# One compare for a group's five columns of windows, and one step for two counters

## What was changed

The five half-precision compares of `windows_of`, each with a single-precision scalar for each partition, become one tensor-tensor compare over all five columns. For it, a new operation first makes a half-precision copy of the first slots, clamped to +-2000 and written twice side by side, and a new semaphore, `pre_near`, holds the compare until that copy is written. The counter of slots at each partition is kept with its sign turned (`SBACK`) beside the first slots, so that one subtraction moves both; the reader of the counter subtracts where it added. The three operands of the compare are laid out in pairs, as those of the one-hot compare are.

```diff
-        SBASE = at(27692, 1)
...
-        PRE = at(27716, WT, F32, WP)
+
+        SLOTS = at(21456, WT + 1)
+        PRE, SBACK = SLOTS[0:WP, 0:WT], SLOTS[:, WT:WT + 1]
+        PREH = at(21480, 2 * WT, F16, WP).rearrange("p (t k) -> p t k", k=2)
...
-            dve.tensor_copy(SBASE, PCOL)
+            dve.tensor_scalar(SBACK, PCOL, -1.0, None, ALU.mult)
...
-                for t in range(WT):
-                    i = dve.tensor_scalar(CMP[:, t, :], IOW[0:WP, 0:GS], PRE[:, t:t + 1], None, ALU.is_ge)
-                i.then_inc(S["cmp_done"], 1)
+                dve.tensor_scalar(PREH, PRE.rearrange("p (t a) -> p t a", a=1).broadcast_to([WP, WT, 2]),
+                                  2000.0, -2000.0, ALU.min, ALU.max).then_inc(S["pre_near"], 1)
+                dve.wait_ge(S["pre_near"], g + 1)
+                dve.tensor_tensor(CMP.rearrange("p t (n k) -> p t n k", k=2),
+                                  IOW[0:WP, 0:GS].rearrange("p (a n k) -> p a n k", a=1, k=2).broadcast_to(
+                                      [WP, WT, GS // 2, 2]),
+                                  PREH.rearrange("p t (a k) -> p t a k", a=1).broadcast_to([WP, WT, GS // 2, 2]),
+                                  ALU.is_ge).then_inc(S["cmp_done"], 1)
...
-                dve.tensor_scalar(CK, ps[6][:, 2:3], SBASE, float(EC), ALU.add, ALU.min).then_inc(S["ck_ready"], 1)
+                dve.tensor_scalar(CK, ps[6][:, 2:3], SBACK, float(EC), ALU.subtract, ALU.min).then_inc(S["ck_ready"], 1)
...
-                dve.tensor_scalar(SBASE, SBASE, float(GS), None, ALU.add)
                 if isinstance(g, int) and g == 0:
                     dve.wait_ge(S["ends_mm"], 1)
-                dve.tensor_scalar(PRE, PRE, -float(GS), None, ALU.add)
+                dve.tensor_scalar(SLOTS, SLOTS, -float(GS), None, ALU.add)
```

More of the change, by code:

```diff
@@ L229, in build @@
             "cmp_done tables_mm tables_read idx_ready gather_asked gather_in keys_made wk_ready ck_ready kr_mm kr_kept "
-            "hot_ready slots_done zeroed win_kept "
+            "pre_near hot_ready slots_done zeroed win_kept "
             "deg_mm deg_plus deg_root dsc_ready upper_done "
```

## The computation

```python
edge_index = jnp.stack([src, dst])
x = _layernorm(x + _L0_gnn_ref(x, edge_index, ...))     # GCN
x = _layernorm(x + _L1_gnn_ref(x, edge_index, ...))     # two SAGE steps
x = _layernorm(x + _L2_gnn_ref(x, edge_index, ...))     # four GRU steps
x = _layernorm(x + _L3_gnn_ref(x, edge_index, ...))     # two GCN steps
# inside each layer:
agg = jax.ops.segment_sum(m[src], dst, num_segments=n)
```

## Where the time went without the edit

| | |
|---|---|
| time, median of 3 runs | 1059.96 us (1059.91 to 1060.31) |
| time of the profiled execution | 1060.28 us |
| span of the profiled execution | 1058.5 us |
| TensorE matmul busy | 932.0 us (88%) |
| VectorE busy | 547.9 us (52%) |
| ScalarE busy | 311.8 us (29%) |
| compares of the five columns (line 633) | 45 instructions |
| one-hot compares (line 696) | 136 instructions |

### Its profile

The page is one execution under the profiler, slowest core; times in us unless marked ns, Lnnn a source line. Parts: engine busy times, 40 slices in busy tenths (PEclk is TensorE's granted clock), DMA queues, the critical chain, the costliest instruction groups (busy, mean ns, idle before and its releaser), DMA issues.

```text
span 1058.5 us, 14933 instructions
## 1 busy us (share of the span) xinstructions
PE 932.0 (88%) x5417; PEld 556.6 (53%) x5418; DVE 547.9 (52%) x1342; ACT 311.8 (29%) x441; POOL 23.6 (2%) x36
## 2 busy tenths in 40 slices
PE   4366655656999999999999999999999999899996
PEld 2255555554456566566445545554564455356454
DVE  8899898886357233266223313332232357534545
ACT  2247788995011110121212212212121234200000
POOL 2100000000000000000000000000000000000000
PEclk9566566555999999999999999999999999999998
DMA  5200000000000000000000000000000000000011
GB/s 135 76 6 10 5 5 5 5 10 2 25 21 23 8 1 2 18 20 25 23 1 1 1 15 1 1 1 15 1 1 25 11 16 20 12 1 1 10 29 32
DMA packets 21256, 16.29 MB, mean 15 GB/s; under 512 B 1405, under 2 KB 20407, under 8 KB 21203
## 3 DMA queue, kind: packets, MB, share of 16 engines
q1 hardware_dynamic: 20610, 14.09, 4.8%
q0 software_dynamic: 592, 1.47, 0.5%
HBM read 10.62 MB, written 4.79 MB: 15 GB/s over the span
## 4 chain that ended last, share of the span: by engine, by line
PE 80%; DVE 10%; ACT 5%; issue 4%; DMA 1%; DVEq 0%; ACTq 0%; SPq 0%
PE windows L1104 54%; PE windows L1061 8%; PE windows L1127 4%; PE windows L1128 4%; DVE arena L696 4%; PE windows L1135 3%; ACT counts L1230 2%; ACT windows L1236 2%; PE windows L1130 2%; PE windows L1129 2%; PE bank L1153 1%; PE windows L1138 1%; PE bank L1163 1%; DVE arena L806 1%; DMA counts<-in_dst 0%
## 5 line engine op out<-in xcount | busy, mean ns | idle before, releaser
L1104 PE MATMUL windows<-counts,arena 125*128 125x500 f16 (+1 forms) x3150 | 613.2, 353 | 5.0 <-DVE arena L812 2.8
L1104 PEld LDWEIGHTS windows<-counts,arena 125*128 125x128 f16 x3150 | 306.7, 97 | 288.7 <-issue 10.9
L1061 PE MATMUL windows<-arena 125*128 125x125 f16 x1088 | 114.6, 289 | 78.9 <-ACT windows L1236 39.1
L696 DVE TENSOR_TENSOR arena<-arena 125x2000 f16<-125x2000 f16 x136 | 155.9, 1198 | 26.9 <-PE windows L1061 25.4
L1061 PEld LDWEIGHTS windows<-arena 125*128 125x128 f16 x1088 | 100.8, 133 | 92.3 <-DVE arena L696 82.1
L811 DVE TENSOR_SCALAR arena<-bank 125x512 f16<-125x512 f32 (+1 forms) x21 | 13.3, 634 | 156.1 <-PE bank L1153 156.1
L1230 ACT ACTIVATE counts<-windows 126x1000 f32 (+2 forms) x79 | 79.1, 1002 | 46.4 <-PE windows L1061 46.1
L1291 ACT ACTIVATE arena<-windows 128x500 f32<-128x500 f32 (+1 forms) x42 | 22.6, 538 | 210.0 <-PE windows L1130 129.6
L1236 ACT ACTIVATE windows<-arena 128x1000 f32<-128x1000 f32 x76 | 76.5, 1007 | 2.4
L849 DVE TENSOR_TENSOR arena<-windows,arena 125x512 f32<-125x512 f32 (+1 forms) x14 | 8.9, 634 | 86.8 <-PE windows L1138 86.8
L1127 PE MATMUL windows<-arena 128*128 128x500 f32 (+1 forms) x112 | 51.5, 540 | 2.1 <-DVE arena L876 2.0
(11 more groups left out here) (270 smaller groups left out, 695.1 us busy)
## 6 DMA issues: line engine op xcount, KB each, us to landing
arena<-in_x SPq DMA_DIRECT2D x1, 1562.5 KB
arena<-in_x SPq DMA_DIRECT2D x4, 250.0 KB
x<-arena SPq DMA_DIRECT2D x4, 250.0 KB
arena<-x SPq DMA_DIRECT2D x4, 250.0 KB
out<-arena SPq DMA_DIRECT2D x4, 250.0 KB
counts<-in_edges SPq DMA_DIRECT2D x1, 781.2 KB
edge_keys<-counts SPq DMA_DIRECT2D x1, 781.2 KB
gate_weights<-counts SPq DMA_DIRECT2D x1, 768.0 KB, 8.4
```

The costliest lines, as they stand in the source:

```text
L696: dve.tensor_tensor(LM[:, r, :, 0:P, :], IO2.rearrange("p (a n) k -> p a n k", a=1).broadcast_to([P, SB, P, 2]), key.rearrange("p (j a k) ...
L1061: pe.matmul(to[i], LM[:, r, i // 2, :, i % 2], LM[:, r, SB // 2 + i // 2, 0:WC, i % 2], start=False, stop=False, skip_group_check=True).th ...
L1104: i = pe.matmul(agg, part[:, k, :], AT[:, k, o_:o_ + m], start=k == 0 and q == 0, stop=k == NC - 1 and q == len(pin) - 1)
```

## Forecast, written ahead of the run

VectorE bounds the count building at first, then TensorE's slots, ScalarE and VectorE in turn. Of 2.7 us saved on VectorE, about 0.25 ahead of the loop and some 1.0 in it give 1.2 us: 1058.8 us, range 1056.8 to 1060.6.

## Timing with the edit

Change in run time: -0.14%.

| | before | after |
|---|---|---|
| time, median | 1059.76 us (1057.78 to 1061.19, 21 runs) | 1058.64 us (1056.28 to 1059.07, 21 runs) |
| ratio of after to before | | 0.9986 (95% interval 0.9980 to 0.9993) |
| time and span of the profiled execution | 1060.28 and 1058.5 us | 1058.71 and 1056.9 us |
| VectorE busy | 547.9 us | 545.2 us |
| TensorE matmul busy | 932.0 us | 931.8 us |

A forecast was written before the change was run, and what follows sets the result against it.

The forecast's parts named there:

- The compare's cost: Compare of each group in the count building: 0.49 us plus copy and wait, 0.69 us in place of 0.90, 0.21 less.
- the way that the prediction feared: Compare at half the hots' rate, 0.85 us, 1.05 with copy and wait: about 1062.3 us; slower by over 0.2%, chance 0.10.
- The first group: First compare, ahead of the loop, on the chain of waits in full: about 0.25 us comes off.
- The counter step: Dropped counter step of each group, 0.15 us long but overlapped by the next: some 0.1 us of VectorE goes.
- The loop: Eight groups after the first: about 0.3 us in three or four where VectorE sets the pace, some 1.0 us; rest lost.

## Looking back

### Why the prediction was right, and where it was not

The prediction was 1058.8 us, 1.2 us less than before; 1058.64 us was measured. The total came out by luck: a term of the sum was too large, and a gain that the prediction did not have made up for it.

**The main cause.** The larger part of the gain is the length of VectorE's program, for which the prediction had no term. Before, VectorE paused for 0.39, 0.35, 0.35 and 0.17 us at four instructions behind the loop, 1.26 us in all, right after waits that had already ended; all four are on the chain of waits in both profiles of the kernel before. The change removed 7 of 1480 instructions, and the pauses moved to places where VectorE's next wait for another engine takes them up. When the changed kernel was given its old length by clears that compute nothing, they came back to their old places, and the median rose from 1057.74 to 1058.86 us. When the kernel before was made 15 instructions longer, the first three went, and the median fell from 1059.78 to 1059.05 us. That the pauses go with the length is shown by the profiles. Their share of the time is less certain: the intervals of these medians overlap, and by stretches the four are worth about 1.1 us, as 0.15 us of the third is given back behind it in each of the seven profiles that lack it.

**The compare's cost: right.** The prediction put the new compare at 0.49 us by the one-hots' rate, and 0.21 us off each group. It took 491 ns, and from the start of its copy to the next one-hot there were 0.60 us in place of 0.81. The rate hangs on the operands' pairs: without them the same compare took 826 ns, so the way that the prediction feared, half the rate with 0.85 us, was sized rightly and did not occur. The Trainium skill (VectorE: DVE Perf Modes, "Mode 2×_1P — pack two bf16 into one 32-bit read") says that two 16-bit values go through in a cycle where neighbours in memory are read with step 1; without the 156 ns that the small copy takes, the compare took 670 and 335 ns, twice as long unpaired, which agrees with that.

**The first group: right.** About 0.25 us were to come off ahead of the loop. The stretch from the counters' first copy to the first one-hot took 10.89 and 10.90 us in two profiles before and 10.62 and 10.61 us after, 0.28 us less. With the first compares done four times it grew by 2.59 us, three times 0.81 and a little, so this place is on the path in full.

**The counter step: 0.1 us predicted, 0.05 measured** (10.90 to 10.85 us where the first compare stayed as it was and the step was merged).

**The loop: mis-sized.** The step that failed is the term of 1.0 us for three or four of the loop's eight groups, in which VectorE was to set the pace: about four tenths of what is saved there were to reach the end. With the loop's compares done twice, 6.5 us more of VectorE lengthened the loop by 0.57 to 1.08 us, 9 to 17%, and the kernel's time allows at most 24%. At these rates the 8 x (0.21 + 0.05) = 2.1 us that the change saves there are worth 0.2 to 0.4 us, and at most 0.5 us, by estimate. They can't be seen by themselves: the loop of the changed kernel took 204.81 us in one profile and 203.34 us in another, that of the kernel before 204.36 and 204.87 us. The rest becomes a wait: VectorE waited 25.4 and 26.3 us in the loop for TensorE's slots before, 28.3 and 26.7 us after, and 20.5 us when it had the compares twice.

So the sum is 0.28 us ahead of the loop, 0.2 to 0.4 us in it, and about 1.1 us of pauses: 1.6 to 1.8 us by estimate. That is more than the 1.1 us between the medians and the 1.5 us of the ratio, and within the measured interval of 0.7 to 2.1 us.

### What to carry to other kernels

Before a few tenths of a us are put down to an operation, look at the stretches that the change doesn't touch: compare the idle time ahead of the same instruction, and the granted clock, in both traces, and take a second profile of each kernel. Time saved on an engine that waits for others in a ring of buffers mostly turns into a longer wait there; do the work twice once and see how much arrives. And a change of some instructions more or fewer can move the time by a tenth of a per cent in unrolled code, so give the old kernel a few idle instructions more before the gain is called that of the new one.

### What the runs showed of the hardware

- VectorE paused for 0.17 to 0.39 us at instructions that lie multiples of 128 apart (768, 128 and 256), where each stood behind a wait. With 7 instructions fewer the places moved by 7, with 15 more by 15. In the changed kernel, at the new places, VectorE's next wait for another engine was shorter by the length of the pause.
- In the first profile of before, transfers of 8192 bytes on an instruction queue begin at 258.0, 870.5, 918.9 and 1054.5 us, each about 0.65 us behind the start of the paused instruction, and others stand within 1.6 us of other multiples of 128 (319.3, 405.2, 485.0, 606.2 and 769.4 us). With 15 instructions more the four stand at 250.5, 860.2, 911.5 and 1050.1 us, where the multiples of 128 then are, while those at 639.1, 844.3 and 989.3 us, which lie near none, move by about 1 us or less. 8192 bytes for 128 instructions would be 64 bytes for each. That the pause is the step into a block whose code has to be made ready fits this, but is argued, not shown; as they begin after the pause, it is not a wait for these very transfers. The Trainium skill (Runtime: NRT & Kernel Launch, "Instruction fetch mechanics") says that engines refill their instructions in 16 KiB blocks of 256, and that crossing a block's border is mostly hidden. The trace differs for VectorE in the size: blocks of 8192 bytes, borders every 128 instructions. It agrees that most crossings are hidden: of ten behind the loop, four show a pause.
- Two executions of one kernel differ by 1.5 us in the loop, which stays open, and by 2.0 us in the sums, of which 1.6 us go with the granted clock of TensorE (0.50 against 0.63 from 258 to 264 us, 0.86 against 1.00 from 918 to 930 us), though neither the instructions nor the data differ.
